# A recommendation tower: ten lookups by one-hot matmul instead of nine in the last four blocks, and one-hots built for one lookup at a time

## The chip, the cores and the metric

The kernel runs on one core of a Trainium2 chip. The metric is the device time of one execution in microseconds: 413.91 us, the median of three runs (412.91 to 414.54).

A core has TensorE (PE: matrix multiplications and transpositions into PSUM), VectorE (DVE) and ScalarE (ACT), which both read PSUM and work on SBUF, GpSimd (POOL), which here only starts gathers, and SyncE (SP), which only starts transfers. They run side by side, each through its own list in order, and wait for one another by semaphores.

## The reference

There are 2048 samples, each with a dense row of 128 numbers and 26 ids into 26 tables of 128 columns. Ten of the tables have 1000 rows, the others 1250, 12500 or 125000.

```python
e = jnp.stack([tbl_0[ids[:, 0]], ..., tbl_25[ids[:, 25]]], axis=1)
T = jnp.concatenate([dense[:, None, :], embs], axis=1)      # 27 vectors of 128 a sample
Z = jnp.einsum('bnd,bmd->bnm', T, T)                        # their dot products
z = Z[:, iu0, iu1]                                          # each pair once: 351
h = jnp.concatenate([z, r_dense], axis=1)                   # 479 columns
h = jnp.maximum(h @ W_top1 + b_top1, 0.0)                   # 512
h = jnp.maximum(h @ W_top2 + b_top2, 0.0)                   # 256
y = h @ W_top3                                              # 1
```

## The kernel before

The batch goes in eight blocks (n = 0 to 7) of 256 samples, each of two halves h of 128. A block needs 26 table rows a sample, and gets them in two ways.

*Gathers.* GpSimd starts one indirect DMA for each field and half (L320): 128 rows of a table, one to a partition. TensorE transposes them (`transposes`, L335), four fields (FG) to a group and PSUM tile `turned`; ScalarE and VectorE copy the groups out in turn (`fields_out`) to `fieldsT`, where a sample's vectors lie with the 128 columns along the partitions. `rows` holds one block's gathers, so that a gather of the next block waits for the transposition of its group (L319).

*Lookups.* A table with at most 1024 rows lies in SBUF, in eight chunks of 128 rows, split in a high and a low part. VectorE compares a field's ids, broadcast over all partitions (`ids_all`), with the row numbers (`onehot_half`, L597): a one-hot matrix of 8 chunks x 256 samples. TensorE multiplies the chunks by it (`onehots`, L345): 8 chunks x 2 parts = 16 matmuls a lookup, summed in one PSUM bank. ScalarE copies the result to `fieldsT` (`onehots_out`).

`ONEHOTS` says how many of the 26 fields of each block are lookups: 7 in block 0, 9 in the others. The rest, `GATHERS`, are 19 in block 0 and 17 in the others: groups of 4, 4, 4, 4 and 1.

A one-hot is made in two halves (half 0: chunks 0 to 3, half 1: chunks 4 to 7). Before, two lookups make a unit (`UNIT`): one instruction compares the ids of both with one chunk's row numbers, so a half of a unit is four instructions of 512 elements, and a drain that counts `onehot_ready`. With nine lookups the fifth unit has one lookup, and its instructions 256 elements. `RING` = 2 units lie in SBUF at a time.

What TensorE does for a block n, in order: the lookups after the first, with the transpositions of half h = 0 between them; layer 1 of block n - 1 (48 matmuls); the Gram matrices of half 0, four tiles of 8 x 4 samples, with the transpositions of half 1 between them; layer 2 of block n - 1; the Gram tiles of half 1 with layer 3 of block n - 1, and, ahead of the last two, the first two groups and the first lookup of block n + 1.

VectorE, in order: the dense field (L625), which waits for all of the last block's Gram tiles; the one-hots that are not yet made, with copies of transposed groups between them; the low parts of the pairs of block n - 1 (`pairs_low`), for which layer 1 waits; two halves of block n + 1; one of four quadrants of each Gram tile (`gram_out`, ScalarE takes three), with two more halves of block n + 1 between; the rest. So four halves (four lookups) are made ahead of a block.

SyncE moves the Gram values of each half to the rows in which layer 1 reads them (`move_pairs`, nine DMAs), when the half's fourth tile has been copied out by both engines; the next half's Gram tiles may be copied out when these have landed. It also loads the ids of block n + 1 in two parts, when VectorE is done with them.

Of the kernel before, what the change touches and what calls it, by code (L numbers as in the profile page):

```python
# [19 lines left out]
CHUNKS = 8  # L20
ONEHOT_ROWS = P * CHUNKS


ONEHOTS = (7, 9, 9, 9, 9, 9, 9, 9)


def pair_moves(fields):
# [8 lines left out]
def dlrm_tower(nc, dense, ids, ids_t, gather_tables, onehot_tables, w1, b1, w2, b2, w3, out):  # L36
    D, B = dense.shape
    BS = 256
# [21 lines left out]
    FG = 4  # L60
    C1, C2 = U1 // P, U2 // P
    HC = CHUNKS // 2
    UNIT, RING = 2, 2
    IDS_PARTS = (slice(0, 2 * UNIT), slice(2 * UNIT, NO))
    STAGES = 3
    ACT_QUADS, DVE_QUADS = (1, 2, 3), (0,)

# [5 lines left out]
    UNITS = [-(-o // UNIT) for o in ONEHOTS]  # L73
    UNITS_BEFORE = [sum(UNITS[:n]) for n in range(NB + 1)]
    LAST_OF_UNIT = [(n, min(UNIT * (u + 1), ONEHOTS[n]) - 1) for n in range(NB) for u in range(UNITS[n])]
    EARLY, EARLY_AT, LAYER3_AT = 2, NG - 2, NH + 1
    EARLY_ONEHOTS = [0, 2] + [1] * (NB - 2)

# [16 lines left out]
    with ExitStack() as ctx:  # L95
        def sb(name, shape, dt=F32):
            return ctx.enter_context(nc.sbuf_tensor(name, shape, dt))
# [9 lines left out]
        row_number = sb("row_number", [P, CHUNKS], F32)  # L107
        row_number_i = sb("row_number_i", [P, CHUNKS], I32)
        ids_all = sb("ids_all", [P, NO, BS], I32)
        onehot = sb("onehot", [P, RING, UNIT, CHUNKS, BS], F32R)  # L110
        fieldsT = sb("fieldsT", [P, GROUPS, QUADS, FS])
        dense_hi = sb("dense_hi", [P, BS], F32R)
        dense_lo = sb("dense_lo", [P, BS], F32R)
# [80 lines left out]
        def last_block(n):  # L194
            return n == NB - 1
# [40 lines left out]
        def _(eng):  # L236
# [1 line left out]
                eng.dma_start(denseT[:, :], dense[:, bass.ts(n, BS)]).then_inc(dense_loaded, 16)  # L238

            def load_ids(n, k):  # L240
                part = IDS_PARTS[k]
                eng.dma_start(ids_all[:, part, :].rearrange("p f b -> p (f b)"),
                              ids_t[n:n + 1, part.start * BS:part.stop * BS]
                              .broadcast_to([P, (part.stop - part.start) * BS])).then_inc(ids_all_loaded[k], 16)

            def load_unit(f):
                whole = unit(f)[0]
# [25 lines left out]
                eng.dma_start(out[bass.ts(n, BS), :].rearrange("b o -> o b"), y_sb).then_inc(y_stored, 16)  # L273

            for n in range(NB - 1):
                eng.wait_ge(onehot_ready, 2 * (UNITS_BEFORE[n] + IDS_PARTS[0].stop // UNIT))
                load_ids(n + 1, 0)
                eng.wait_ge(onehot_ready, 2 * UNITS_BEFORE[n + 1])
                load_ids(n + 1, 1)
                if n == 0:  # L280
                    for f in range(ONEHOTS[0] + 1, NO):
                        eng.wait_ge(lo_made, f)
                        load_unit(f)
                    eng.wait_ge(lo_made, NO)
# [42 lines left out]
        def _(eng):  # L327
            def bank(use):
                return layer_ps[NUMBER[use] % 2]
# [15 lines left out]
            def onehots(n, f):  # L345
                use = ("onehot", n, f)
                wait_bank(use)
                if n == 0 or f >= ONEHOTS[n - 1]:
                    eng.wait_ge(lo_made, f + 1)
                for half in range(2):  # L350
                    u = UNITS_BEFORE[n] + f // UNIT
                    eng.wait_ge(onehot_ready, 2 * u + half + 1)
                    for c in range(HC):
                        for part in (table_hi, table_lo):
                            mm = eng.matmul(bank(use)[:, 0:BS], part[:, f, half * HC + c, :],  # L355
                                            onehot[:, u % RING, f % UNIT, half * HC + c, :],
                                            start=(half == 0 and c == 0 and part is table_hi),
                                            stop=(half == 1 and c == HC - 1 and part is table_lo))
                    mm.then_inc(bank_made if half else onehot_half_used, 1)
# [235 lines left out]
        @block.vector  # L595
        def _(eng):
            def onehot_half(n, i):  # L597

                u, half = UNITS_BEFORE[n] + i // 2, i % 2
                first, last = i // 2 * UNIT, LAST_OF_UNIT[u][1]  # L600
                eng.wait_ge(ids_all_loaded[0 if last < IDS_PARTS[0].stop else 1], 16 * (n + 1))
                if u >= RING:
                    m, f = LAST_OF_UNIT[u - RING]
                    if half:
                        eng.wait_ge(bank_made, NUMBER["onehot", m, f] + 1)
                    else:
                        eng.wait_ge(onehot_half_used, LOOKUPS[m] + f + 1)
                for c in range(half * HC, (half + 1) * HC):
                    eng.tensor_scalar(onehot[:, u % RING, 0:last + 1 - first, c, :], ids_all[:, first:last + 1, :],  # L609
                                      row_number[:, c:c + 1], None, ALU.is_equal)  # L610
                eng.drain().then_inc(onehot_ready, 1)

            def fields_out(n, h, g):
# [61 lines left out]
            for n in range(NB):  # L675
                early = EARLY if n else 0
                if n == 0:
                    for k in range(max(TG[n], ONEHOTS[n])):
                        if k < ONEHOTS[n]:
                            if k % UNIT == 0:  # L680
                                onehot_half(0, k)
                                onehot_half(0, k + 1)
                            split_low(k)
                        if 0 < k <= TG[n]:
                            fields_out(n, 0, k - 1)
                    dense_field(n)
                    split_low(ONEHOTS[0])
                else:
                    dense_field(n)
                    for k in range(max(TG[n] - early, ONEHOTS[n])):  # L690
                        if k + ahead < 2 * UNITS[n]:
                            onehot_half(n, k + ahead)
                        if k + early < TG[n]:
                            fields_out(n, 0, k + early)
# [90 lines left out]
```

## Time and profile before

| what | value |
|---|---|
| median of three runs | 413.91 us |
| the profiled execution | 413.91 us |
| its span, first to last instruction | 412.2 us |
| TensorE busy | 369.6 us (90%) |
| GpSimd busy | 296.4 us (72%) |
| VectorE busy | 208.8 us (51%) |
| ScalarE busy | 178.5 us (43%) |
| gathers | 276 |
| mean granted TensorE clock | 0.97 |

Busy times are of one execution. A matmul's record is longer than its share of TensorE, since matmuls overlap; their starts tell the pace. The chain is the work that ended last, followed back from the last instruction. A granted clock of 1.00 is 2.4 GHz, 0.50 is 1.2 GHz.

### The profile page before, as it was taken

The numbers are of one execution on the slowest core, as the hardware profiler recorded it, in microseconds if no ns is written. First come the engines' busy times: TensorE is split into PE (matmuls) and PEld (weight loads), VectorE is DVE, ScalarE is ACT, GpSimd is POOL, SyncE is SP. The second block draws the span as 40 slices with busy tenths as digits, with TensorE's granted clock in tenths as the row PEclk, the third lists the DMA queues.
The fourth block names the chain that finished last, engine by engine and source line by source line (L and its number), as shares of the span: only waits on it lengthen the run. The fifth ranks groups of instructions, "written<-read, shape, count | busy, mean of one in ns | idle before, by whom it ended". The sixth has DMA issues, their size and how long they took to land.

```text
span 412.2 us, 7810 instructions
## 1 busy us (share of the span) xinstructions
PE 369.6 (90%) x2948; PEld 352.8 (86%) x2948; DVE 208.8 (51%) x490; ACT 178.5 (43%) x390; POOL 296.4 (72%) x291
## 2 busy tenths in 40 slices
PE   0849568899999999999999999999999999999966
PEld 0838458799989998999989998999889998999945
DVE  5756922573518662593429461785248361832210
ACT  3432431633544452644454353544364354445512
POOL 6777877777777777777777777777777777773420
PEclk9979957999999999999999999999999999999989
DMA  7963413242223413251223313251224323221110
GB/s 243 328 220 117 146 49 106 54 151 79 54 76 85 147 51 82 61 173 46 68 73 115 117 46 86 69 166 45 71 71 125 101 57 80 64 53 33 20 21 0
DMA packets 22848, 38.64 MB, mean 94 GB/s; under 512 B 7269, under 2 KB 14655, under 8 KB 22813
## 3 DMA queue, kind: packets, MB, share of 16 engines
q0 software_dynamic: 9536, 18.29, 16.6%
q1 hardware_dynamic: 13276, 19.86, 15.2%
q8 instruction: 24, 0.39, 0.4%
q14 instruction: 12, 0.09, 0.1%
HBM read 35.02 MB, written 0.01 MB: 85 GB/s over the span
## 4 chain that ended last, share of the span: by engine, by line
POOL 64%; issue 19%; PE 11%; DMA 3%; SPq 1%; ACT 1%; DVE 0%; ACTq 0%; POOLq 0%
POOL rows L320 63%; PE layer L355 4%; PE gram_ps L370 2%; DMA rows<-in_table,gather_ids 1%; PE layer L387 1%; PE layer L389 1%; SPq L226 1%; PE layer L388 1%; DMA pairs<-gram 1%; PE layer L423 1%; PE turned L342 1%; POOL pairs L226 1%; DMA pairs<-rows 1%; DMA gather_ids<-in_ids 0%; ACT gram L518 0%
## 5 line engine op out<-in xcount | busy, mean ns | idle before, releaser
L320 POOL DMA_INDIRECT rows<-in_table,gather_ids x276 | 288.6, 1046 | 85.3 <-issue 83.2
L355 PE MATMUL layer<-onehot,table_hi 128*128 128x256 f32 x560 | 139.1, 289 | 11.5 <-DVE table_lo L667 10.8
L355 PE MATMUL layer<-onehot,table_lo 128*128 128x256 f32 x560 | 136.0, 283 | 0.0
L609 DVE TENSOR_SCALAR onehot<-ids_all,row_number 128x512 fp32r<-128x512 int32 (+1 forms) x312 | 125.6, 464 | 17.7 <-PE layer L355 8.8
L370 PE MATMUL gram_ps<-fieldsT 128*122 128x104 f32 x1024 | 123.0, 276 | 5.3 <-ACT gram L518 3.9
L370 PEld LDWEIGHTS gram_ps<-fieldsT 128*122 128x122 f32 x1024 | 118.6, 193 | 10.0 <-ACT gram L518 5.1
L355 PEld LDWEIGHTS layer<-onehot,table_hi 128*128 128x128 f32 x560 | 107.5, 192 | 11.6 <-issue 10.8
L355 PEld LDWEIGHTS layer<-onehot,table_lo 128*128 128x128 f32 x560 | 107.5, 192 | 0.0
L518 ACT ACTIVATE gram<-gram_ps 26x208 f32<-26x208 f32 x180 | 60.7, 337 | 63.6 <-PE gram_ps L370 37.3
L490 ACT ACTIVATE fieldsT<-layer 128x256 f32<-128x256 f32 x70 | 44.7, 638 | 74.7 <-PE layer L355 74.4
L342 PE MATMUL turned<-ident,rows 128*128 128x128 f32 x276 | 48.8, 284 | 18.6 <-DMA rows<-in_table,gather_ids 17.7
L662 DVE COPY gram<-gram_ps 26x208 f32<-26x208 f32 x60 | 21.1, 360 | 82.0 <-PE gram_ps L370 48.4
L342 PEld LDWEIGHTS turned<-ident,rows 128*128 128x128 f32 x276 | 33.9, 146 | 25.0 <-DMA rows<-in_table,gather_ids 19.2
L619 DVE COPY fieldsT<-turned 128x512 f32<-128x512 f32 (+2 forms) x40 | 26.2, 655 | 49.4 <-PE turned L342 47.9
L483 ACT ACTIVATE fieldsT<-turned 128x512 f32<-128x512 f32 (+2 forms) x40 | 27.8, 695 | 7.0 <-PE turned L342 6.5
L387 PE MATMUL layer<-pairs_hi,w_hi 126*128 126x256 f32 (+1 forms) x96 | 28.0, 291 | 2.9 <-DVE pairs L640 2.9
L423 PE MATMUL layer<-h,w_sb 128*128 128x256 f32 x128 | 29.0, 379 | 0.0
L523 ACT ACTIVATE h<-layer,b_sb 128x256 f32<-128x256 f32 x32 | 15.2, 475 | 31.4 <-PE layer L389 31.4
L389 PE MATMUL layer<-pairs_hi,w_lo 126*128 126x256 f32 (+1 forms) x96 | 27.7, 289 | 0.0
L388 PE MATMUL layer<-pairs,w_hi 126*128 126x256 f32 (+1 forms) x96 | 27.5, 287 | 0.0
L423 PEld LDWEIGHTS layer<-h,w_sb 128*128 128x128 f32 x128 | 23.7, 190 | 2.9
L387 PEld LDWEIGHTS layer<-pairs_hi,w_hi 126*128 126x128 f32 (+1 forms) x96 | 18.9, 197 | 3.1 <-DVE pairs L640 3.1
(40 smaller groups left out, 173.4 us busy)
## 6 DMA issues: line engine op xcount, KB each, us to landing
ids_all<-in_ids_t SPq DMA_DIRECT2D x8, 640.0 KB
rows<-in_table,gather_ids POOLq DMA_INDIRECT x276, 2.6
ids_all<-in_ids_t SPq DMA_DIRECT2D x8, 512.0 KB
gram<-in_tables SPq DMA_DIRECT2D x7, 512.0 KB, 6.4
denseT<-in_dense SPq DMA_DIRECT2D x8, 128.0 KB, 2.4
h<-in_tables SPq DMA_DIRECT2D x2, 512.0 KB, 7.0
h<-in_w SPq DMA_DIRECT2D x4, 256.0 KB, 3.1
pairs<-gram SPq DMA_DIRECT2D x15, 39.0 KB
```

The costliest lines, as they stand in the source:

```text
L320: eng.indirect_dma_start(rows[:, h, f, :], None, gather_tables[f], bass.IndirectOffsetOnAxis(ap=gather_ids[:, n * TB + h, f:f + 1], axis=0))\
L342: mm = eng.transpose(turned_ps[t % 2][:, at:at + P], rows[:, h, f, :], ident[:, :])
L355: mm = eng.matmul(bank(use)[:, 0:BS], part[:, f, half * HC + c, :], onehot[:, u % RING, f % UNIT, half * HC + c, :], start=(half == 0 and ...
L370: mm = eng.matmul(gram_ps[m % 2][0:GM, g, 0:QUADS * NI], left, right, start=True, stop=True)
L387: eng.matmul(ps, w_hi, hi, start=(first and k == tiles[0]), stop=False)
L388: eng.matmul(ps, w_hi, lo, start=False, stop=False)
L389: mm = eng.matmul(ps, w_lo, hi, start=False, stop=(last and k == tiles[-1]))
L423: mm = eng.matmul(bank(use)[:, 0:BS], w2_sb[:, k, c * P:(c + 1) * P], h1[:, k, :], start=(k == 0), stop=(k == C1 - 1))
L483: eng.activation(to, of, ACT.Copy).then_inc(turned_out[0], 1)
L490: eng.activation(fieldsT[:, :, :, NI - f].rearrange("p (h g) q -> p h q g", g=GR), layer_ps[k % 2][:, 0:BS].rearrange("p (h q g) -> p h q ...
L518: eng.activation(to, of, ACT.Copy).then_inc(gram_out_act, 1)
L609: eng.tensor_scalar(onehot[:, u % RING, 0:last + 1 - first, c, :], ids_all[:, first:last + 1, :], row_number[:, c:c + 1], None, ALU.is_equal)
```

## The change

Three things change together.

1. `ONEHOTS` becomes 10 in blocks 4 to 7. One field more of these is a lookup, one fewer is gathered: 16, four full groups. The tenth table is loaded and split in block 0.
2. Units go. VectorE makes each lookup's one-hot by itself: a half is four instructions of 256 elements, and a drain. The ring holds 7 halves.
3. Between a block's lookup stages VectorE makes three halves, and then one at each of four Gram tiles, up to 7 halves (3.5 lookups). In the lookup stage it makes two halves where it made one. The ids come in parts of five fields.

```diff
-ONEHOTS = (7, 9, 9, 9, 9, 9, 9, 9)
+ONEHOTS = (7, 9, 9, 9, 10, 10, 10, 10)
...
-    UNIT, RING = 2, 2
-    IDS_PARTS = (slice(0, 2 * UNIT), slice(2 * UNIT, NO))
+    RING = 7
+    IDS_HALF = NO // 2
...
-        onehot = sb("onehot", [P, RING, UNIT, CHUNKS, BS], F32R)
+        onehot = sb("onehot", [P, RING, HC, BS], F32R)
...
-                eng.wait_ge(onehot_ready, 2 * (UNITS_BEFORE[n] + IDS_PARTS[0].stop // UNIT))
+                eng.wait_ge(onehot_ready, 2 * (LOOKUPS[n] + IDS_HALF))
                 load_ids(n + 1, 0)
-                eng.wait_ge(onehot_ready, 2 * UNITS_BEFORE[n + 1])
+                eng.wait_ge(onehot_ready, 2 * LOOKUPS[n + 1])
                 load_ids(n + 1, 1)
...
                 for half in range(2):
-                    u = UNITS_BEFORE[n] + f // UNIT
-                    eng.wait_ge(onehot_ready, 2 * u + half + 1)
+                    s = 2 * (LOOKUPS[n] + f) + half
+                    eng.wait_ge(onehot_ready, s + 1)
...
             def onehot_half(n, i):
-
-                u, half = UNITS_BEFORE[n] + i // 2, i % 2
-                first, last = i // 2 * UNIT, LAST_OF_UNIT[u][1]
...
-                for c in range(half * HC, (half + 1) * HC):
-                    eng.tensor_scalar(onehot[:, u % RING, 0:last + 1 - first, c, :], ids_all[:, first:last + 1, :],
-                                      row_number[:, c:c + 1], None, ALU.is_equal)
+                for c in range(HC):
+                    eng.tensor_scalar(onehot[:, s % RING, c, :], ids_all[:, f, :],
+                                      row_number[:, half * HC + c:half * HC + c + 1], None, ALU.is_equal)
                 eng.drain().then_inc(onehot_ready, 1)
...
                     for k in range(max(TG[n] - early, ONEHOTS[n])):
-                        if k + ahead < 2 * UNITS[n]:
-                            onehot_half(n, k + ahead)
+                        for i in (2 * k + ahead, 2 * k + 1 + ahead):
+                            if i < 2 * ONEHOTS[n]:
+                                onehot_half(n, i)
...
-                    for i in range(2):
+                    for i in range(3):
                         onehot_half(n + 1, ahead)
                         ahead += 1
...
-                    if not last_block(n) and ahead < 2 * RING:
+                    if not last_block(n) and ahead < RING:
                         onehot_half(n + 1, ahead)
                         ahead += 1
```

VectorE in block 4, from the copy of the dense field to the Gram stage, before (512-wide one-hots read 128x2x256; x8 is eight instructions in a row, two halves; `turned` is a group of transposed fields, `pairs` what layer 1 multiplies):

```order
L625 COPY fieldsT<-denseT 128x2x4x32
L609 TENSOR_SCALAR onehot<-ids_all,row_number 128x2x256 x8
L619 COPY fieldsT<-turned 128x4x32x4
L609 TENSOR_SCALAR onehot<-ids_all,row_number 128x2x256 x8
L609 TENSOR_SCALAR onehot<-ids_all,row_number 128x256 x8
L640 TENSOR_TENSOR pairs<-pairs,pairs_hi 126x512
L640 TENSOR_TENSOR pairs<-pairs,pairs_hi 124x256
L609 TENSOR_SCALAR onehot<-ids_all,row_number 128x2x256 x8
```

The same place after the change:

```order
L620 COPY fieldsT<-denseT 128x2x4x32
L604 TENSOR_SCALAR onehot<-ids_all,row_number 128x256 x16
L614 COPY fieldsT<-turned 128x4x32x4
L604 TENSOR_SCALAR onehot<-ids_all,row_number 128x256 x36
L635 TENSOR_TENSOR pairs<-pairs,pairs_hi 126x512
L635 TENSOR_TENSOR pairs<-pairs,pairs_hi 124x256
L604 TENSOR_SCALAR onehot<-ids_all,row_number 128x256 x12
```

Ahead of the low parts of the pairs stand 13 halves of one lookup each (52 instructions; 11 halves in blocks 1 to 3), where four halves of two lookups and two of one stood (24 instructions).

TensorE at the end of block 7, before (`gram_ps` is a Gram tile's matmuls, `h,w_sb` layer 2, `h,ones` layer 3):

```order
L370 MATMUL gram_ps<-fieldsT 122x104 x8
L342 MATMUL turned<-ident,rows 128x128 x4
L370 MATMUL gram_ps<-fieldsT 122x104 x8
L342 MATMUL turned<-ident,rows 128x128
L370 MATMUL gram_ps<-fieldsT 122x104 x32
L423 MATMUL layer<-h,w_sb 128x256 x8
```

After the change:

```order
L365 MATMUL gram_ps<-fieldsT 122x104 x8
L338 MATMUL turned<-ident,rows 128x128 x4
L365 MATMUL gram_ps<-fieldsT 122x104 x40
L418 MATMUL layer<-h,w_sb 128x256 x8
L426 MATMUL layer<-h,ones 1x256
```

The group with a single field is gone, and the Gram tiles of half 0 and half 1 follow each other.

## Rows read from the trace of the kernel before

**Rows 1.** The page, part 4: shares of the chain that ended last, by engine.
```profile
POOL 64%; issue 19%; PE 11%; DMA 3%; SPq 1%; ACT 1%; DVE 0%; ACTq 0%; POOLq 0%
```
**Rows 2.** Timeline of GpSimd: start us, duration us, engine, line, work, [idle before].
```profile
172.94 1.26 POOL L320 DMA_INDIRECT rows<-in_table,gather_ids  x1 [0.30 <-issue]
...
180.16 0.94 POOL L320 DMA_INDIRECT rows<-in_table,gather_ids  x1 [0.30 <-issue]
...
374.41 0.95 POOL L320 DMA_INDIRECT rows<-in_table,gather_ids  x1 [0.31 <-issue]
```
**Rows 3.** Waits of TensorE, 123.3 to 412.2: us in total, times, longest us.
```profile
PE gram_ps L370 <- ACT gram L518: 3.2, 5, 0.9
...
PE turned L342 <- DMA rows<-in_table,gather_ids: 0.7, 3, 0.3
```
**Rows 4.** Timeline of TensorE in block 3: the stage's first transposition, layer 1's first matmul.
```profile
168.70 0.60 PE L342 MATMUL turned<-ident,rows 128*128 128x128 f32 x4
...
185.00 0.28 PE L387 MATMUL layer<-pairs_hi,w_hi 126*128 126x256 f32 x1
```
**Rows 5.** Windows, the lookup stages of blocks 1 to 7: length, busy us (instructions), clock.
```profile
168.70:185.00 16.30, 16.29 (x139) 16.05 (x138) 14.15 (x35) 7.71 (x15) 12.66 (x12) 1.00 0.45 133
214.10:230.36 16.26, 16.26 (x140) 16.07 (x138) 14.11 (x35) 7.71 (x15) 12.65 (x12) 1.00 0.44 133
...
sum 115.28, PE 112.54 PEld 110.57 DVE 95.88 ACT 53.81 POOL 89.91; mean PE 16.08 PEld 15.80 DVE 13.70 ACT 7.69 POOL 12.84
```
**Rows 6.** The chain in order of time, block 7: start us, us, what.
```profile
355.61 11.31 PE layer L355 x96
```
**Rows 7.** Groups by shape: out and in, count, busy us, mean ns, idle before.
```profile
L609 DVE TENSOR_SCALAR onehot<-ids_all,row_number 128x512 fp32r<-128x512 int32 x248 | 105.1, 484 | 14.6 <-PE layer L355 7.3 <-issue 4.2 <-DMA ids_all<-in_ids_t 2.9
...
L609 DVE TENSOR_SCALAR onehot<-ids_all,row_number 128x256 fp32r<-128x256 int32 x64 | 20.6, 383 | 3.1 <-issue 1.5 <-PE layer L355 1.5
```
**Rows 8.** Timeline of VectorE in block 3's lookup stage.
```profile
169.19 0.45 DVE L625 COPY fieldsT<-denseT 128x256 f32<-128x256 f32 x1
...
174.19 0.74 DVE L619 COPY fieldsT<-turned 128x512 f32<-128x512 f32 x1
174.91 1.68 DVE L609 TENSOR_SCALAR onehot<-ids_all,row_number 128x512 fp32r<-128x512 int32 x4
...
178.68 1.29 DVE L609 TENSOR_SCALAR onehot<-ids_all,row_number 128x256 fp32r<-128x256 int32 x4 [0.23 <-PE layer L355]
180.16 1.31 DVE L609 TENSOR_SCALAR onehot<-ids_all,row_number 128x256 fp32r<-128x256 int32 x4 [0.19 <-issue]
181.60 1.03 DVE L640 TENSOR_TENSOR pairs<-pairs,pairs_hi 126x512 fp32r<-126x512 f32 x2
```
**Rows 9.** Timeline of VectorE in block 0's Gram stage.
```profile
58.95 0.36 DVE L662 COPY gram<-gram_ps 26x208 f32<-26x208 f32 x1 [6.97 <-PE gram_ps L370]
...
71.32 0.69 DVE L667 TENSOR_TENSOR w_lo<-h,w_hi 128x512 fp32r<-128x512 f32 x1 [8.16 <-ACT w_hi L543]
```
**Rows 10.** Timeline of all engines at the fourth Gram tile of block 4.
```profile
244.78 1.06 ACT L518 ACTIVATE gram<-gram_ps 26x208 f32<-26x208 f32 x3 [0.30 <-PE gram_ps L370]
244.78 0.36 DVE L662 COPY gram<-gram_ps 26x208 f32<-26x208 f32 x1 [1.03 <-PE gram_ps L370]
...
245.87 0.91 SPq L226 DMA_DIRECT2D pairs<-gram  x1
```
**Rows 11.** Timeline of all engines at the fourth Gram tile of block 7.
```profile
380.97 0.27 PE L342 MATMUL turned<-ident,rows 128*128 128x128 f32 x1
...
381.46 0.35 DVE L619 COPY fieldsT<-turned 128x128 f32<-128x128 f32 x1
...
381.92 0.32 PE L370 MATMUL gram_ps<-fieldsT 128*122 128x104 f32 x1 [0.67 <-issue]
```
**Rows 12.** Windows: length, busy us of PE, PEld, DVE, ACT, POOL, then the granted clock.
```profile
16.00:26.00 10.00, 6.69 (x55) 6.07 (x53) 6.83 (x12) 6.68 (x9) 8.17 (x7) 1.00 0.78 239
...
398.10:401.60 3.50, 3.46 (x16) 3.46 (x17) 0.00 (x0) 0.48 (x1) 0.00 (x0) 0.51 0.02 5
```

More of the change, by code:

```diff
@@ L71, in dlrm_tower @@
     LOOKUPS = [sum(ONEHOTS[:n]) for n in range(NB + 1)]
-    UNITS = [-(-o // UNIT) for o in ONEHOTS]
-    UNITS_BEFORE = [sum(UNITS[:n]) for n in range(NB + 1)]
-    LAST_OF_UNIT = [(n, min(UNIT * (u + 1), ONEHOTS[n]) - 1) for n in range(NB) for u in range(UNITS[n])]
     EARLY, EARLY_AT, LAYER3_AT = 2, NG - 2, NH + 1
@@ L240, in load_ids @@
             def load_ids(n, k):
-                part = IDS_PARTS[k]
+                part = slice(k * IDS_HALF, (k + 1) * IDS_HALF)
                 eng.dma_start(ids_all[:, part, :].rearrange("p f b -> p (f b)"),
-                              ids_t[n:n + 1, part.start * BS:part.stop * BS]
-                              .broadcast_to([P, (part.stop - part.start) * BS])).then_inc(ids_all_loaded[k], 16)
+                              ids_t[n:n + 1, k * IDS_HALF * BS:(k + 1) * IDS_HALF * BS].broadcast_to([P, IDS_HALF * BS]))\
+                   .then_inc(ids_all_loaded[k], 16)
             def load_unit(f):
@@ L350, in onehots @@
                 for half in range(2):
-                    u = UNITS_BEFORE[n] + f // UNIT
-                    eng.wait_ge(onehot_ready, 2 * u + half + 1)
+                    s = 2 * (LOOKUPS[n] + f) + half
+                    eng.wait_ge(onehot_ready, s + 1)
                     for c in range(HC):
                         for part in (table_hi, table_lo):
-                            mm = eng.matmul(bank(use)[:, 0:BS], part[:, f, half * HC + c, :],
-                                            onehot[:, u % RING, f % UNIT, half * HC + c, :],
+                            mm = eng.matmul(bank(use)[:, 0:BS], part[:, f, half * HC + c, :], onehot[:, s % RING, c, :],
                                             start=(half == 0 and c == 0 and part is table_hi),
@@ L597, in onehot_half @@
             def onehot_half(n, i):
-                u, half = UNITS_BEFORE[n] + i // 2, i % 2
-                first, last = i // 2 * UNIT, LAST_OF_UNIT[u][1]
[L601 to L605, printed above, removed]
-                    else:
-                        eng.wait_ge(onehot_half_used, LOOKUPS[m] + f + 1)
-                for c in range(half * HC, (half + 1) * HC):
-                    eng.tensor_scalar(onehot[:, u % RING, 0:last + 1 - first, c, :], ids_all[:, first:last + 1, :],
-                                      row_number[:, c:c + 1], None, ALU.is_equal)
+                f, half = i // 2, i % 2
+                s = 2 * LOOKUPS[n] + i
+                eng.wait_ge(ids_all_loaded[f // IDS_HALF], 16 * (n + 1))
+                if s >= RING:
+                    j, j_half = (s - RING) // 2, (s - RING) % 2
+                    if j_half:
+                        m = max(m for m in range(NB) if LOOKUPS[m] <= j)
+                        eng.wait_ge(bank_made, NUMBER["onehot", m, j - LOOKUPS[m]] + 1)
+                    else:
+                        eng.wait_ge(onehot_half_used, j + 1)
+                for c in range(HC):
+                    eng.tensor_scalar(onehot[:, s % RING, c, :], ids_all[:, f, :],
+                                      row_number[:, half * HC + c:half * HC + c + 1], None, ALU.is_equal)
                 eng.drain().then_inc(onehot_ready, 1)
@@ L679, in _ @@
                         if k < ONEHOTS[n]:
-                            if k % UNIT == 0:
-                                onehot_half(0, k)
-                                onehot_half(0, k + 1)
+                            onehot_half(0, 2 * k)
+                            onehot_half(0, 2 * k + 1)
                             split_low(k)
```

## The prediction

> **What bounds the kernel now.** I read the page first: by the chain that ended last, GpSimd's gathers take 64% of the span and the pauses between them most of the 19% called issue [rows 1]. Between two gathers GpSimd pauses 0.30 or 0.31 us, from its first to its last at 374.41 (276 rows of this pattern) [rows 2]: it waits for nobody. So far that says: fewer gathers, less time. The second view is what TensorE waits for from 123.3 us on (blocks 2 to 7): for gathered rows 0.7 us in three waits, for ScalarE's evictions of the Gram matrices 3.2 us in five [rows 3]. TensorE therefore has next to no slack: GpSimd's 45.4 us a block (168.70 to 214.10) [rows 5] are also what TensorE needs. Two engines are the bound together, and work taken from one and given to the other is paid.
>
> The place of the change is what I call the lookup stage: from the first transposition after a block's Gram matrices to the first layer-1 matmul of the block before. In block 3 it runs from 168.70 to 185.00 [rows 4]. The seven stages of blocks 1 to 7 are 115.28 us together (the sum of seven rows; block 3 has 16.30), and TensorE is busy in 112.54 of them [rows 5]. Six lookups in a row take 11.31 us [rows 6]: 96 matmuls of 0.118 us, 0.94 us for half a lookup, 1.88 us for one.
>
> **What VectorE pays for a one-hot.** A one-hot is what a lookup multiplies its table by; a half of one is four instructions and a drain. Before, one instruction serves two lookups (512 wide, 484 ns, 248 of them); the ninth lookup has none to share with (256 wide, 383 ns, 64 of them) [rows 7]. So the trace shows the new form already, in every block. Its halves start at 178.68 and 180.16, and the next operation at 181.60 [rows 8]: 1.48 and 1.44 us a half. I take 1.45. A lookup then costs VectorE 2.90 us, and TensorE 1.88. Only the seven halves made ahead hide that.
>
> **The lookup stage after the change.** Take the stage's start as zero. VectorE ends the dense copy at 0.94 (169.19 + 0.45 - 168.70) [rows 4, 8]. Halves 0 to 6 lie ready; half 7 is next, and then all the others, with one copy of transposed fields between (0.74) [rows 8]. With nine lookups 11 halves remain: the last is ready at 0.94 + 0.74 + 11 x 1.45 = 17.63. With ten there are 13: 20.53. TensorE, unhindered, would start its last half at 16.30 - 0.94 = 15.36 with nine and at 17.24 with ten. It reaches half 7 at about 15.36 - 10 x 0.94 = 5.96, when VectorE has had it since 2.39; this lead of 3.6 us shrinks by 0.51 a half and is gone after seven. From there VectorE sets the pace. The ring is not what holds it: the slot that a half needs was read seven halves earlier.
>
> Behind the last half VectorE still has the low parts of the pairs, 1.03 us [rows 8], for which layer 1 waits; before, they were made some microseconds ahead of layer 1 and cost nothing. TensorE's own last half ends 0.94 after the one-hot, so the low parts end last: layer 1 starts at 18.66 with nine lookups and 21.56 with ten. Sum over blocks 1 to 3 and 4 to 7: 3 x 18.66 + 4 x 21.56 - 115.28 = **+26.9 us**. Of this 4 x 1.88 = 7.5 is the added lookups, the rest is waiting for VectorE.
>
> A rule that speaks against the change stands in the Trainium skill, "VectorE: DVE Perf Modes", section "The TRN2 errata — SBUF-src ops pay a fixed extra latency per instruction": operands of 512 elements or more, since each instruction pays a fixed latency. The trace agrees: half the elements take 383 of 484 ns [rows 7].
>
> **The other edits.** Eight gathers go, each 0.95 + 0.30 us [rows 2]: 10.0 us off GpSimd, and nothing off the end, as TensorE's waits for rows are 0.7 us [rows 3] and it now comes later to every one of them. The eight transpositions and the eight small evictions of a group with one field go too. In blocks 4 to 6 the transpositions lie in the stage that VectorE now paces or ahead of a wait; worth nothing. In block 7 the last one starts at 380.97, VectorE copies it out from 381.46, and the next Gram matmul starts at 381.92 [rows 11]; without it that matmul follows at once, and the tail behind it moves: **-0.95 us**.
>
> In the Gram stage VectorE now has four halves of 1.45 between its evictions, where it had two 512-wide ones. SyncE's moves of the pairs wait for tile 3's evictions: ScalarE's three end at 245.84, VectorE's one at 245.14, and the first move is issued at 245.87 [rows 10]. VectorE may be 0.70 late for nothing. Before, it sat idle 1.03 us ahead of that eviction [rows 10], so a half of 1.45 in its way makes it about 0.4 late: I take zero. The other end, a whole half late, is 0.75 in each of blocks 1 to 6, 4.5 us. SyncE's loads of ids carry five rows each instead of four and five; they come between the moves, ahead of their use, and I take zero.
>
> Block 0: VectorE makes 21 narrow halves of 1.45 instead of ten wide ones of 1.87 (1.68 and a drain of 0.19) [rows 8] and two narrow: 19 x 1.45 - 10 x 1.87 = 8.9 us more, besides the rows of one more table. Against that stand two idle stretches of 6.97 and 8.16 us there [rows 9], and block 0 waits for gathers. I take zero; all of it uncovered would be +8.9.
>
> **Sum.** The profiled execution took 413.91 us (span 412.2 and 1.7 around it), which is also the median. 413.9 + 26.9 - 0.95 = **439.8 us**.
>
> **Rivals.**
> A, faster. The chain is GpSimd's, and its end comes 10.0 us earlier: 403.9. For it: the chain [rows 1]. It decides if TensorE's added 1.88 us a block fill waits for gathers; those waits are 0.7 us in six blocks, not 7.5 [rows 3].
>
> B, VectorE keeps up. If a half costs no more than TensorE's 0.94, only the added matmuls count: 413.9 + 7.5 - 0.95 = 420.5. Against it: the 1.44 and 1.48 us [rows 8], in a stretch without other work between. The section named above gives 58 + elements / 2 cycles at 0.96 GHz: by it I estimate 0.19 us an instruction and 0.97 a half with the drain, hence this rival's time. The trace disagrees (383 ns) [rows 7].
>
> C, gathers slowed by one-hots. Beside 512-wide one-hots a gather took 1.26 us (172.94), beside 256-wide ones 0.94 (180.16) [rows 2]. If every gather came to 1.26 + 0.30, the 34 of a block would take 53.0 us; my blocks 1 to 3 take 45.4 + 18.66 - 16.30 = 47.8. GpSimd would add 5.2 in each of three: 455.5. In blocks 4 to 7, 32 x 1.56 = 49.9 stays under 50.7. Against it: the narrow form let the gather pass. In the Trainium skill, "SBUF — State Buffer", section "SBUF: two separate sides", VectorE's two-port mode and GpSimd lock each other out of one port pair; the slow gathers agree with that.
>
> D, TensorE's clock falls to 1.2 GHz, because it pauses in every half. The last six halves at 1.88 instead of 1.45 and layer 1's 48 matmuls at twice 0.118: 8.3 us a block, 498 in all. In the coming stage TensorE is busy 0.94 of 1.45, 65%. At 67% busy the granted clock was 1.00 (16 to 26 us); 0.51, the level of 1.2 GHz, was granted from 398.1 to 401.6 [rows 12], behind a wait.
>
> **How the numbers follow.** My case has 0.80, B 0.08, A 0.04, C 0.05, D 0.03. My case's own ends: the least certain term is the length of a half, of which two rows speak; a tenth of a microsecond under the quicker of them, 1.34, would take off 85 x 0.11 = 9.4. Uncovered work in block 0 adds 8.9, or evictions a whole half late 4.5. So 430.4 to 448.7, and I give 429 to 449: B, A, C and D stay outside, 0.2 together. Faster by over 0.5% (what a measurement here can tell from no change): 0.04, A. Within: 0.02. Slower: 0.94.
>
> **What would show it.** One-hot halves 1.45 us apart, 13 in a row in blocks 4 to 7; TensorE waiting for one-hots 2 to 3 us a block, where before it had no such wait; the lookup stage at 18.7 and 21.6 us; GpSimd waiting for transpositions in later blocks and off the chain; its gathers at 0.95. I am wrong if halves come faster than TensorE reads them, if gathers beside them take 1.26 throughout, or if the granted clock drops in the stage.

## The result, and the profile after

The changed kernel takes 431.99 us (median of four runs, 428.78 to 432.79), the kernel before it, run beside it on the same chip, 413.41 (412.85 to 414.54). It takes 1.043 times as long, with an interval of 1.037 to 1.049. Ratios here are of the fast runs and not quotients of the two medians, and one slow execution below (452.74 us, without drains) is left out of its ratio. The forecast was 439.8 in a range of 429 to 449. The direction and the place are as forecast; the price was put some 8 us too high.

The accounting below is of the profiled executions: 428.58 us after (span 426.8), 413.91 before (span 412.2). Cut by the same events as in the prediction (the first transposition of a lookup stage, layer 1's first matmul), their spans differ by 14.5 us in this way (the medians differ by 18.6; the profiled execution is the quickest of the changed kernel's five, and the rest is not accounted for):

| stretch | before | after | difference | forecast |
|---|---|---|---|---|
| start to block 1's lookup stage | 77.31 | 74.69 | -2.6 | 0 |
| seven lookup stages | 115.28 | 134.44 | +19.2 | +26.9 |
| from layer 1 to the next stage, blocks 1 to 6 | 174.2 | 173.0 | -1.2 | 0 |
| from layer 1 in block 7 to the end | 45.50 | 44.68 | -0.8 | -0.95 |

The page's chain, part 4, which was GpSimd's [rows 1]:

```profile
PE 41%; DVE 16%; SPq 11%; DVEq 8%; issue 8%; DMA 7%; POOL 5%; ACT 4%; ACTq 0%
```

GpSimd has fallen from 64% to 5%. VectorE, which had 0%, stands there with 16% and its queue (the drains' counts) with 8%. The windows of the lookup stages of blocks 3 and 5 and the sum of all seven, which answer to [rows 5] (length, busy us of PE, PEld, DVE, ACT, POOL with their instructions, granted clock, DMA share, GB/s):

```profile
167.88:185.63 17.75, 17.20 (x140) 16.31 (x138) 15.24 (x50) 7.61 (x15) 13.79 (x14) 1.00 0.37 100
...
263.74:283.99 20.25, 19.46 (x155) 18.19 (x153) 17.72 (x58) 8.06 (x15) 15.42 (x16) 1.00 0.35 94
...
sum 134.44, PE 128.29 PEld 119.90 DVE 116.64 ACT 54.95 POOL 88.44; mean PE 18.33 PEld 17.13 DVE 16.66 ACT 7.85 POOL 12.63
```

With nine lookups a stage takes 17.75 us (forecast 18.66), with ten 19.64 to 20.78 (forecast 21.56). The granted clock is 1.00 in all seven. PE's busy time is near the stage's length again, but that hides the wait: TensorE's timeline in block 5 shows it better, by the first matmul of each half. Between two of these lines seven more matmuls stand, 0.12 us apart:

```profile
278.92 0.35 PE L351 MATMUL layer<-onehot,table_hi 128*128 128x256 f32 x1 [0.22 <-DVEq L606]
...
280.16 0.39 PE L351 MATMUL layer<-onehot,table_hi 128*128 128x256 f32 x1
...
281.58 0.35 PE L351 MATMUL layer<-onehot,table_hi 128*128 128x256 f32 x1 [0.22 <-DVEq L606]
```

Two halves from 278.92 to 281.58 are 1.33 us each, where TensorE alone needs 0.94. As a wait the view counts only 0.22 of it (4.1 us in 18 waits for L606, the drain, from 74.7 to the end), since a matmul's record runs on for 0.28 and covers the rest. The waits of TensorE from 74.7 to 426.8, as in [rows 3]:

```profile
PE layer L351 <- DVEq L606: 4.1, 18, 0.4
PE gram_ps L365 <- ACT gram L513: 3.0, 6, 0.7
```

The wait for gathered rows has left this list. The pace is VectorE's, in the same stage (as in [rows 8]):

```profile
264.47 1.15 DVE L604 TENSOR_SCALAR onehot<-ids_all,row_number 128x256 fp32r<-128x256 int32 x4
...
271.92 1.32 DVE L604 TENSOR_SCALAR onehot<-ids_all,row_number 128x256 fp32r<-128x256 int32 x4 [0.19 <-issue]
273.42 1.32 DVE L604 TENSOR_SCALAR onehot<-ids_all,row_number 128x256 fp32r<-128x256 int32 x4 [0.19 <-PE layer L351]
...
276.26 1.14 DVE L604 TENSOR_SCALAR onehot<-ids_all,row_number 128x256 fp32r<-128x256 int32 x4 [0.19 <-issue]
277.60 1.14 DVE L604 TENSOR_SCALAR onehot<-ids_all,row_number 128x256 fp32r<-128x256 int32 x4 [0.19 <-issue]
...
282.86 1.03 DVE L635 TENSOR_TENSOR pairs<-pairs,pairs_hi 126x512 fp32r<-126x512 f32 x2
```

Here is the miss. A half is not 1.45 us long but 1.14 + 0.19 = 1.33, or 1.32 + 0.19 = 1.51. What makes the difference is GpSimd's timeline in the same stretch:

```profile
272.90 0.94 POOL L316 DMA_INDIRECT rows<-in_table,gather_ids  x1 [0.30 <-issue]
...
276.67 1.03 POOL L316 DMA_INDIRECT rows<-in_table,gather_ids  x1 [0.30 <-issue]
278.00 1.03 POOL L316 DMA_INDIRECT rows<-in_table,gather_ids  x1 [0.30 <-issue]
279.33 1.03 POOL L316 DMA_INDIRECT rows<-in_table,gather_ids  x1 [0.30 <-issue]
```

Either a gather takes 0.94 us and one of the four one-hot instructions beside it takes 0.2 more (271.92, 273.42), or the instructions run through and the gather takes a little longer, until the drain behind them (276.67 and on: it then starts every 1.33 us, in step with the halves). The two halves that the prediction read, 1.48 and 1.44 [rows 8], each had a gather of the first kind in it, 0.97 and 0.94 long (178.88 and 180.16).

Block 0 came 2.6 us earlier. TensorE's waits for gathered rows up to block 1's lookup stage, first before:

```profile
PE turned L342 <- DMA rows<-in_table,gather_ids: 15.2, 15, 2.4
```

and after:

```profile
PE turned L338 <- DMA rows<-in_table,gather_ids: 2.1, 1, 2.1
```

These waits fell by 13.1 us, but TensorE's other waits in the same views grew from 12.9 to 24.2, most of them for VectorE, so that little of it came out at the end.

The gather numbered 34, counted from zero, starts at 47.39 where it started at 52.62.

### The profile page after: what moved, and what is told of

It is laid out like the page before. It is cut to its first block, busy times and chain, and to the rows that moved or that the text cites. A ratio compares the mean times of both kernels' runs of the same rounds, so it can differ in the third digit from the quotient of the medians.

```text
span 426.8 us, 8326 instructions
## 1 busy us (share of the span) xinstructions
PE 383.9 (90%) x3004; PEld 363.6 (85%) x3004; DVE 257.6 (60%) x767; ACT 180.4 (42%) x391; POOL 278.7 (65%) x283
## 4 chain that ended last, share of the span: by engine, by line
PE 41%; DVE 16%; SPq 11%; DVEq 8%; issue 8%; DMA 7%; POOL 5%; ACT 4%; ACTq 0%
PE gram_ps L365 17%; DVE onehot L604 15%; SPq L222 11%; PE layer L351 7%; DVEq L606 7%; POOL rows L316 4%; PE layer L382 4%; PE turned L338 4%; PE layer L384 4%; PE layer L383 4%; DMA pairs<-gram 3%; ACT gram L513 3%; DMA rows<-in_table,gather_ids 1%; DMA h<-in_tables 1%; DMA h<-in_w 1%
## 5 line engine op out<-in xcount | busy, mean ns | idle before, releaser
L316 POOL DMA_INDIRECT rows<-in_table,gather_ids x268 | 270.9, 1011 | 89.0 <-issue 80.4
L604 DVE TENSOR_SCALAR onehot<-ids_all,row_number 128x256 fp32r<-128x256 int32 x592 | 177.5, 361 | 20.8 <-issue 14.9
L351 PE MATMUL layer<-onehot,table_hi 128*128 128x256 f32 x592 | 152.5, 296 | 21.7 <-DVE table_lo L662 11.1
L351 PE MATMUL layer<-onehot,table_lo 128*128 128x256 f32 x592 | 146.4, 285 | 0.0
L351 PEld LDWEIGHTS layer<-onehot,table_hi 128*128 128x128 f32 x592 | 114.3, 193 | 29.8 <-issue 23.1
L351 PEld LDWEIGHTS layer<-onehot,table_lo 128*128 128x128 f32 x592 | 114.7, 194 | 0.0
L485 ACT ACTIVATE fieldsT<-layer 128x256 f32<-128x256 f32 x74 | 46.9, 634 | 90.7 <-PE layer L351 87.0
L338 PE MATMUL turned<-ident,rows 128*128 128x128 f32 x268 | 41.8, 281 | 4.9 <-DVE fieldsT L614 2.8
L222 POOL DMA_DIRECT2D pairs<-gram x4 | 3.5, 890 | 37.0 <-ACT gram L513 37.0
L478 ACT ACTIVATE fieldsT<-turned 128x512 f32<-128x512 f32 (+2 forms) x36 | 25.8, 718 | 2.9 <-PE turned L338 2.5
```

Source lines behind the costliest of these rows:

```text
L222: eng.dma_start(pairs[at:at + NI - i, 0:k, h * P:(h + 1) * P].bitcast(F32), gram_of(n, h)[i:NI, i:i + k, :]).then_inc(moved, 16)
L316: eng.indirect_dma_start(rows[:, h, f, :], None, gather_tables[f], bass.IndirectOffsetOnAxis(ap=gather_ids[:, n * TB + h, f:f + 1], axis=0))\
L338: mm = eng.transpose(turned_ps[t % 2][:, at:at + P], rows[:, h, f, :], ident[:, :])
L485: eng.activation(fieldsT[:, :, :, NI - f].rearrange("p (h g) q -> p h q g", g=GR), layer_ps[k % 2][:, 0:BS].rearrange("p (h q g) -> p h q ...
L604: eng.tensor_scalar(onehot[:, s % RING, c, :], ids_all[:, f, :], row_number[:, half * HC + c:half * HC + c + 1], None, ALU.is_equal)
```

## The experiments

Each kernel's time is compared with the kernel before, run on the same chip in the same rounds (medians 413.0 to 414.0).

### Nine lookups throughout: the two parts of the change apart

```diff
-ONEHOTS = (7, 9, 9, 9, 10, 10, 10, 10)
+ONEHOTS = (7, 9, 9, 9, 9, 9, 9, 9)
...
-    IDS_HALF = NO // 2
+    IDS_HALF = 5
```

This is the changed kernel without its first part (the ids still come as five fields and the rest).

> The changed kernel with nine lookups in blocks 4 to 7 again (17 gathers), one-hots still made for one lookup at a time; the ids come in parts of five and four fields. Theory T (VectorE's narrow halves pace the lookup stage, the tenth lookup pays its own matmuls and two halves more): blocks 4 to 6 take what blocks 1 to 3 take in the changed kernel, 46.5 us instead of 49.4, so 4 x 2.9 = 11.6 less and the last group's 0.95 us back: 421 us. Rival L (the added lookups are the whole cost, narrow one-hots cost nothing): 411 to 413. Rival N (narrowing is the whole cost): still about 430.

Measured: 420.38 us (420.17 to 421.97), ratio 1.017 (1.012 to 1.023). The stages come to 17.55 to 17.83, 8.6 more in all than before:

```profile
sum 123.84, PE 119.38 PEld 112.47 DVE 107.21 ACT 53.49 POOL 93.08; mean PE 17.05 PEld 16.07 DVE 15.32 ACT 7.64 POOL 13.30
```

That is the price of parts 2 and 3 of the change together, not of the narrow form alone: the lead, too, is shorter, 3.5 lookups where four lay ready before. One half more ahead, the old lead, would take about 1.35 off a stage of 17.69 on the mean. By this estimate it would be 16.3, where the kernel before took 16.5, so the shorter lead alone may carry the whole 8.6. A ring of eight halves was not run. The tenth lookup in four blocks adds the other 10.6 (134.44 - 123.84), 2.65 a block: two halves of VectorE at 1.33, not TensorE's 1.88.

The converse, ten lookups in the last four blocks with 512-wide one-hots in pairs (the kernel before), needs more SBUF than there is: layer 2 keeps one quarter of its weights and uses it for all four products, so that the output is another, at the same instructions.

```diff
-ONEHOTS = (7, 9, 9, 9, 9, 9, 9, 9)
+ONEHOTS = (7, 9, 9, 9, 10, 10, 10, 10)
...
-        w2_sb = sb("w2_sb", [P, C1, U2])
+        w2_sb = sb("w2_sb", [P, 1, U2])
```

> The kernel before with ten lookups in blocks 4 to 7 (16 gathers), one-hots still made for two lookups at a time. SBUF has no room for both, so the weights of layer 2 are cut to one of their four chunks, which all four products use (its output is not the reference's); the row numbers' integers lie in a free piece of the Gram tile. Theory T: VectorE's wide halves keep up (ten lookups are five whole units), TensorE pays 4 x 1.88 us, and the last single group's 0.95 us go: 413.4 + 7.5 - 0.95 = 420 us. Rival N (narrowing is the whole cost): 412.5. Rival A (the gathers are the bound): 404.

Measured: 419.05 us (418.17 to 419.81), ratio 1.013 (1.008 to 1.018). The stages of blocks 4 and 5 and the sum of all seven:

```profile
212.93:232.10 19.17, 18.14 (x154) 17.71 (x153) 15.89 (x37) 8.08 (x15) 14.99 (x14) 1.00 0.44 128
260.67:278.37 17.70, 17.70 (x154) 17.70 (x153) 15.57 (x37) 8.12 (x15) 14.04 (x13) 1.00 0.44 134
...
sum 119.54, PE 117.59 PEld 116.79 DVE 100.51 ACT 55.31 POOL 91.72; mean PE 16.80 PEld 16.68 DVE 14.36 ACT 7.90 POOL 13.10
```

The last three are 17.70 each, TensorE busy throughout, 1.2 above the same stages before. Block 4's is 2.9 above, with one wait of 1.0 us for gathered rows; the rest of its delay was not traced. Blocks 1 to 3 are 2.3 below, so that the sum is 4.3 above. A tenth lookup therefore costs time even where VectorE keeps up, and the eight gathers that go do not pay for it: GpSimd alone was not the bound, although it led the chain.

### Are gathers a bound at all?

```diff
+    GATHERED = 5
...
-            return 16 * sum(GATHERS[m] > f for m in range(n + 1))
+            return 16 * sum(GATHERS[m] > f for m in range(min(n + 1, GATHERED)))
...
-            for n in range(NB):
+            for n in range(GATHERED):
```

The changed kernel gathers for blocks 0 to 4 alone; the later blocks use the rows that lie there. So 96 gathers are left out, and the output is another.

> The changed kernel without the gathers of blocks 5 to 7 (their rows are those of the last block that was gathered, so the output is not the reference's). Theory T with a port that VectorE and GpSimd share: without gathers every one-hot half takes 1.26 us (three starts 0.263 apart and 0.455 with the drain) instead of 1.33 to 1.51; the stage of ten lookups falls from about 20.5 to 18.9 in blocks 5 to 7: 432 - 3 x 1.6 = 427. Rival (a half costs 1.33 to 1.5 by itself): 432. Rival A (gathers bound the kernel): far lower, by more than 10 us.

Measured: 427.95 us (426.42 to 428.62), ratio 1.033 (1.027 to 1.038). Without 96 gathers of 1.25 us it is 4 us faster than the changed kernel's median, and its span is the same 426.8 us as that of the changed kernel's profile. The three stages with no gather beside them:

```profile
264.48:284.10 19.62, 19.06 (x154) 18.14 (x153) 17.08 (x58) 8.07 (x15) 0.00 (x0) 1.00 0.16 47
312.71:332.33 19.62, 19.07 (x154) 18.14 (x153) 17.08 (x58) 8.07 (x15) 0.00 (x0) 1.00 0.16 47
360.96:380.58 19.62, 19.06 (x154) 18.14 (x153) 16.98 (x57) 8.05 (x15) 0.00 (x0) 1.00 0.04 11
```

They are equal to 0.01 us, and VectorE's halves in them start 1.33 apart. The 1.26 expected of an undisturbed half was wrong. The working, with starts from VectorE's timeline: first half 0.74 us after the stage's start, eleven halves of 1.327, two of 1.26 (the operation behind them is no one-hot), 0.64 for the copy, 1.12 from the pairs to layer 1: 19.62. With gathers beside it the stage of block 5 was 20.25, that of block 6 20.78: gathers cost 0.6 to 1.2 us a stage, by holding up one-hots. These 1.8 us do not show in the span, since this execution reached block 5's stage 0.7 later, and its tail behind block 7's stage was 1.5 longer, at a mean granted clock of 0.93 instead of 0.96.

### The lead

If VectorE's pace sets the stage, halves made ahead are worth their full length. Two kernels turn this term, one each way. First a shorter ring in the changed kernel:

```diff
-    RING = 7
+    RING = 5
```

> The changed kernel with a ring of 5 halves for 7: two halves fewer are made ahead in the Gram stage, and two more in each of the seven lookup stages. Theory: in those stages VectorE is the pace, so each half that moves in costs its own length, 1.33 without a gather and 1.51 beside one, some 1.4: 7 x 2 x 1.4 = 19.6 more, 451 us, stages of 20.5 (nine lookups) and 23.3 (ten). Rival: TensorE's and VectorE's paces are not what sets the stage (the wait is for a gathered group or for the pairs), the lead is worth nothing: 432 us.

Measured: 447.71 us (446.44 to 448.3), ratio 1.083 (1.080 to 1.085). The sum of the seven stages:

```profile
sum 153.07, PE 136.94 PEld 121.98 DVE 133.64 ACT 54.65 POOL 95.07; mean PE 19.56 PEld 17.43 DVE 19.09 ACT 7.81 POOL 13.58
```

153.07 - 134.44 = 18.63 us for 14 halves that were moved into the stages: 1.33 each (the profiled spans are 19.7 apart, the medians 15.7). Then nine lookups throughout and two more halves ahead, made between the Gram tiles of half 0 and those of half 1:

```diff
-    RING = 7
+    RING, EVERY = 9, 7
...
-                    if not last_block(n) and ahead < RING:
+                    if not last_block(n) and ahead < EVERY:
...
+                while not last_block(n) and ahead < RING:
+                    onehot_half(n + 1, ahead)
+                    ahead += 1
```

> As narrow9, but the ring holds nine halves: two more are made ahead, behind the weighted layer-2 output, where VectorE waits some 5 us for the pairs to be moved. Theory T (VectorE is slower than TensorE only inside the lookup stage, so a longer lead hides it): two halves are 2.7 us of lead, more than the 1.6 us that a stage of nine lookups lost; stages come back to about 16.3 us, 7 x 1.5 = 10.5 us less than narrow9, 410.5, and with block 0's 2.6 us that would be below the kernel before. Rival (VectorE has no time left in a block, or the moved halves delay the Gram stage): as narrow9, 421, or slower.

Measured: 407.47 us (406.63 to 407.72), ratio 0.984 (0.979 to 0.989): faster than both kernels, and 12.9 below the same kernel with seven halves ahead. Its stages:

```profile
sum 111.63, PE 110.73 PEld 110.49 DVE 97.63 ACT 53.59 POOL 85.13; mean PE 15.82 PEld 15.78 DVE 13.95 ACT 7.66 POOL 12.16
```

16.0 to 16.1 us from block 2 on, with TensorE busy throughout: the lead now lasts to the stage's end, VectorE is off the path, and TensorE is the bound. Ten lookups with this lead were not tried: nine ring slots beside ten tables need one slot more than the kernel with ten lookups in pairs, for which SBUF had no room already.

### Why block 0 came earlier

```diff
+    WIDTH = [1] + [UNIT] * (NB - 1)
...
-                first, last = i // 2 * UNIT, LAST_OF_UNIT[u][1]
+                first, last = i // 2 * WIDTH[n], LAST_OF_UNIT[u][1]
```

The kernel before, with units of one lookup in block 0 alone (the other uses of `UNIT` follow).

> The kernel before, but block 0 makes its seven one-hots for one lookup at a time (256-wide instructions); blocks 1 to 7 are untouched. Theory: 256-wide one-hots let the gathers beside them through sooner, and that alone made block 0 of the changed kernel shorter: the 34th gather starts at 47 to 48 us (52.6 before), block 1's first transposition comes at 74.5 to 75.5 (77.31 before), and since GpSimd and TensorE are equally long in the other blocks the end moves with it: about 410.8 us. Rival: block 0 was shorter because of the half one-hots made ahead at the Gram tiles or because of the other order of work, not the width: first transposition at 77.3, 413.5 us. Third: the narrow one-hots' 8.9 us of VectorE are uncovered: up to 422 us.

Measured: 412.23 us (410.61 to 413.31), ratio 0.998 (0.996 to 1.000). Both theories got half. The gather numbered 34 starts at 48.64, 4.0 us before its time in the kernel before, so narrow one-hots do let gathers through. But block 1's stage starts at 77.27, as before. In between, TensorE waited for gathered rows, 4.4 us in three waits from 47 to 77, and then this (windows, as above):

```profile
67.50:72.90 5.40, 5.40 (x26) 5.40 (x27) 1.39 (x4) 2.29 (x6) 4.18 (x5) 0.50 0.17 49
72.90:77.20 4.30, 4.30 (x41) 4.30 (x41) 0.36 (x1) 1.01 (x3) 3.39 (x4) 0.98 0.23 61
```

For 5.4 us the granted clock was 0.50, the level of 1.2 GHz, and 26 matmuls of lookups started 0.21 us apart instead of 0.118: 2.4 us lost. Without that the stage would start at 74.9 by estimate, near the changed kernel's 74.69. But the other two kernels had such stretches in block 0 as well (0.50 from 54 to 66 us before, from 60 to 63 in the changed kernel), so the estimate proves little. The early gathers are shown; that they make up the 2.6 us of block 0, or move the end of the whole kernel by more than the 0.2%, is not.

### What the drain is worth

Each half ends with a drain that counts it. The changed kernel without drains:

```diff
                     eng.tensor_scalar(onehot[:, s % RING, c, :], ids_all[:, f, :],
-                                      row_number[:, half * HC + c:half * HC + c + 1], None, ALU.is_equal)
-                eng.drain().then_inc(onehot_ready, 1)
+                                      row_number[:, half * HC + c:half * HC + c + 1], None, ALU.is_equal)\
+                       .then_inc(onehot_ready, 1)
...
-                    eng.wait_ge(onehot_ready, s + 1)
+                    eng.wait_ge(onehot_ready, HC * (s + 1))
```

> The changed kernel without the drain behind each half: every one-hot instruction counts the semaphore itself, and the readers wait for four counts a half. Theory: instructions of a half start 0.265 us apart and the drain keeps the next half 0.27 us off, so halves without it come 4 x 0.265 = 1.06 apart, 1.25 where a gather meets one, some 1.13 on the mean: the stages come to 16.4 with nine lookups (TensorE's own) and 18.3 with ten, 12 us in all off: 420 us. Rival: the last instruction's own latency is what the drain shows, the next half would wait as long for other reasons, or counting at each instruction costs as much as the drain: 432 us.

Measured: 447.46 us (444.54 to 452.74), ratio 1.080 (1.075 to 1.084): 15.5 slower than with drains, outside both forecasts. The part that was forecast came out: halves start 1.05 apart, and the stages sum to 121.68, 12.8 less. What was lost lies behind them, where four Gram stages took 34.4 to 38.1 us instead of 28.8. VectorE in the stage of block 5:

```profile
280.10 9.52 DVE L604 TENSOR_SCALAR onehot<-ids_all,row_number 128x256 fp32r<-128x256 int32 x36
289.54 1.01 DVE L635 TENSOR_TENSOR pairs<-pairs,pairs_hi 126x512 fp32r<-126x512 f32 x2
290.48 3.23 DVE L604 TENSOR_SCALAR onehot<-ids_all,row_number 128x256 fp32r<-128x256 int32 x12
```

and GpSimd beside it:

```profile
279.23 0.94 POOL L316 DMA_INDIRECT rows<-in_table,gather_ids  x1 [0.30 <-issue]
280.48 14.05 POOL L316 DMA_INDIRECT rows<-in_table,gather_ids  x1 [0.30 <-issue]
294.83 0.94 POOL L316 DMA_INDIRECT rows<-in_table,gather_ids  x1 [0.30 <-issue]
```

One gather took 14.05 us: from 280.48 until 0.82 after VectorE's unbroken row had ended at 293.71. Six gathers in this run took 4.8 us or more. TensorE's waits for rows behind them, from 74 us to the end, and the Gram stage of block 6:

```profile
PE turned L338 <- DMA rows<-in_table,gather_ids: 16.9, 23, 1.0
...
344.15:380.68 36.53, 33.45 (x236) 31.09 (x235) 12.39 (x37) 13.09 (x32) 28.24 (x28) 0.86 0.24 63
```

Of these waits 15.2 us lie in the four long Gram stages. There the granted clock was 0.86 to 0.96 as well, where it was 1.00 in the changed kernel, and TensorE was busy for 15.0 us more. So the four stages' 28.4 us are in about equal parts waiting for rows and slower matmuls.

Whether the missing pause does this, or the four counts a half, is told apart by a drain behind every second half, with the counts left as they are:

```diff
                        .then_inc(onehot_ready, 1)
+                if half:
+                    eng.drain()
```

> The changed kernel with a drain behind every second half (each one-hot instruction counts the semaphore itself, as in the run without drains). That run had gathers of up to 14.05 us, each over when VectorE's unbroken row of 52 one-hot instructions was; the theory is that a gather beside such a row gets through only in the pause that a drain makes. Then here a gather waits at most for one lookup's eight instructions: no gather over 0.94 + 8 x 0.27 = 3.1 us, where the run without drains had six over 4 us and the changed kernel none over 1.9. Two halves come 2 x 1.05 + 0.27 = 2.4 us apart and 2.6 beside a gather, so the stages shorten to about 16.7 (nine lookups) and 19 (ten), which would be 424 us; the longer gathers can take it back: 424 to 432. Rival: not the missing pause but the four counts a half on the semaphore held the gathers up: gathers of 10 us and more stay, 445 us.

Measured: 424.94 us (422.56 to 426.51), ratio 1.026 (1.020 to 1.032). No gather is longer than 1.92 us, so it is the missing drain and not the counts. The stages sum to 128.96, 5.5 less than in the changed kernel, and the time is at the quick end of what was expected: 7 us under the changed kernel's median, 4.2 by the profiled spans, since the shorter halves are kept and the gathers lose little.

### The changed kernel once more

> The changed kernel once more, for a second profile. Its times lie between 428.8 and 432.8 us, wider than any other kernel's here. Theory: the difference lies in the granted clock of the tail behind the last lookup stage, where TensorE waits; the seven lookup stages are the same within 0.5 us. Rival: it lies in the lookup stages, where gathers fall on one-hots by chance: the sum of the stages differs from 134.4 by the difference of the times.

Measured: 428.67 us, span 426.9, stages 17.45 to 17.75 and 19.62 to 20.66, 134.0 in all. This says nothing on the question, since the second profile is as quick as the first. The mean granted clock does not sort the executions either: 0.968 in this span of 426.9 and in one of 429.4. The executions of 431 to 433 us left no trace, and where their 3 us lie stays open.

## Why the prediction was right, and where it was not

**The bound.** That GpSimd and TensorE were equally long, and that GpSimd's lead on the chain was worth nothing, held: without 96 gathers the changed kernel kept its span, and four lookups more for eight gathers fewer, at a pace that VectorE keeps, made the kernel before 1.3% slower. Rival A fell with that. GpSimd now waits for transpositions, up to 6.5 us at a time, and its last gather starts at 360.36, not 374.41 [rows 2].

**VectorE's pace in the lookup stage.** The mechanism is shown from both sides: two halves fewer ahead cost 18.6 us in the stages, two more gained 12.2 there (nine lookups), and the stage fell to TensorE's own 16.0 to 16.1. Against this time, and 17.70 with ten lookups, TensorE waited 1.7 us a stage with nine and 1.9 to 3.1 with ten in the changed kernel, about the forecast 2 to 3. Rival B, by which VectorE keeps up, gave 420.5 and fell; the section of the Trainium skill's "VectorE: DVE Perf Modes" named there led to an estimate of 0.97 us for a half, and the trace shows 1.33 with its drain. Its advice, operands of 512 elements or more, fits VectorE's price: a lookup takes it 1.87 us in the wide form [rows 8] and 2.67 in the narrow one. It does not decide the kernel's time, since with nine halves ahead the narrow form is the faster kernel.

**The step that failed: "I take 1.45", the length of a half.** It was read from two halves that each had a gather in them. The single instructions of these halves tell it: one of the four took 0.49 us in the first and 0.53 in the second, the others about 0.35. An undisturbed half is 1.33, a disturbed one 1.51. On the mean of the seven stages it is 1.376: each stage, as read in block 5, has 0.74 us ahead of the first half, 0.63 for the copy (269.94 to 270.57) and 1.13 from the pairs to layer 1 (282.86 to 283.99), which leaves 134.44 - 7 x 2.50 = 116.94 for 85 halves. That is 85 x 0.074 = 6.3 of the 7.8 us by which the stages were put too high. The other 1.5 is 7 x 0.21 from those three terms, put at 0.94, 0.74 and 1.03: a record ends some 0.1 to 0.2 us after the next instruction has begun, so starts should have been added, not durations. That the forecast is 7.8 us over the median, too, is chance. Against the profiled execution it is 11.2 over: the stages' 7.8, block 0's 2.6 and the Gram stages' 1.2, less the tail's 0.15 (and 0.2 by which spans and times differ). The median lies 3.4 above that execution for reasons that no trace shows, and the profiled 428.58 is itself just below the range: that the median fell into the range is partly luck.

**Block 0, "I take zero."** It gained 2.6 us. The price, 19 narrow halves, was weighed; that they let the gathers by, for which block 0 waited 15.2 us, was seen for the later blocks (rival C's rows) and not applied here. How much of the 2.6 us this is stays open.

**The Gram stage, at zero.** It gained 0.2 us a block, 1.2 in all. This was not traced to a cause by a run; that the waits for rows are gone goes with it.

**The tail, -0.95.** It measured -0.8 to the end. Behind the last group of four transpositions the Gram matmuls follow without a pause: from layer 1's first matmul to layer 2's it is 21.11 us where it was 22.05, the forecast 0.95 almost exactly.

**Rival C**, gathers slowed by one-hots, gave 455.5. The mean gather took 1011 ns in the changed kernel, so it did not happen; but its mechanism is real, as the runs without drains show, and it was the drain every 1.33 us that kept it off. **Rival D** fell: the granted clock was 1.00 in all seven stages, though TensorE waited in them for one-hots.

## What to carry to other kernels

Where one engine feeds another in a ring, compare the two paces per slot; if the feeder is slower, the lead is used up at the difference, and a slot made ahead in a stage where the feeder is idle is worth the feeder's whole time for it, until the stage is down to the other engine's own time. Splitting work into narrower instructions and adding work to the faster-fed engine both pay the feeder's price, so first make sure that the lead covers them: the same narrow one-hots are 1.7% slower than the kernel before with seven halves ahead and 1.6% faster with nine. And before a duration is taken from a row, look inside the group at its single instructions and at what ran on the neighbouring engine.

## What the runs showed of the hardware

VectorE's one-hot instructions and GpSimd's gathers hold each other up, and not evenly. Usually a gather costs one VectorE instruction 0.2 us; but it can lose, and then it waits until the row of instructions is over: 14.05 us beside 48 one-hot instructions, 0.265 us apart, and the two for the pairs between them. In the same run three gathers passed in 0.94 us each through an unbroken row of 16 such instructions just before (274.66 to 279.55), so such a row doesn't always hold one; what decides it stayed open. Nor does it always take an idle VectorE to end it: a gather of 4.83 us was over at 124.80, just after VectorE had gone on, without a pause, from a row of 16 one-hot instructions to a copy out of PSUM (124.60). A pause of 0.16 to 0.19 us behind a drain was enough to let one through. In the Trainium skill, "SBUF — State Buffer", section "SBUF: two separate sides", whoever comes first has the shared port pair for its whole instruction, and the other is blocked. No run here shows the port itself. If it is what the gather waited for, the trace goes further: the pair passed from one VectorE instruction to the next, some fifty times, with the gather still waiting.

A drain that looks like a mere cost (1.33 - 1.05 = 0.28 us a half) was thus worth 15.5 us here, part of it through the clock. One behind each second half is the better bargain, by 7 us at the medians.
